# Order of two groups of VectorE work in one tick of a recommender kernel: four row weights and eight one-hots

### What is the reference?

```
cur  = [mat_table[mid], cat_table[cat]]                      # 512 x 128
hist = [mat_table[hist_mid], cat_table[hist_cat]]            # 512 x 200 x 128
z1   = sigmoid([cur, hist, cur - hist, cur * hist] @ w1 + b1)  # 256 wide
z2   = sigmoid(z1 @ w2 + b2)                                 # 128 wide
score = z2 @ w3 + b3, masked;  p = softmax(score over tokens)
pooled = sum over tokens of p * hist
out  = mlp([user, cur, pooled, ...])                         # 512 x 2, with batch norms
```

### Which lines change?

In each tick VectorE writes the four row weights before the eight one-hots of the tick. Before, it wrote them after the one-hots and, in every fourth tick, after the masked scores. The instructions, their operands and their waits are the same.

```diff
--- before.py
+++ after.py
@@ -1214,6 +1214,16 @@
                     wait(dve, exps_scaled, z.n + 1)
                     dve.nop(nofuse=True)
                     dve.transpose(weights[:, 0:width], exps[:, 0:width]).then_inc(weights_ready, 1)
+                z = t.ago(1)
+                if z.within:
+                    wait(dve, z1_done, M1 * (z.q - 1))
+                    if isinstance(z.q, int) and z.q == 0:
+                        dve.wait_ge(base_ready, 1)
+                    for g in range(G):
+                        last = dve.scalar_tensor_tensor(out=w_row[:, z.two, g, :], in0=w_prod,
+                                                        scalar=cur_t[:, bass.ds(z.row(g), 1)],
+                                                        in1=ps_base[:, 0:H1], op0=ALU.mult, op1=ALU.add)
+                    last.then_inc(w_row_ready, 1)
                 if t.within:
                     count = t.products()
                     wait(dve, cats_done, t.q - 1)
@@ -1246,16 +1256,6 @@
                                              in1=mask_term[:, 0:width], scale=-1.0, scalar=CLAMP,
                                              op0=ALU.add, op1=ALU.min,
                                              accum_out=neg_max[:, :]).then_inc(neg_scores_ready, 1)
-                z = t.ago(1)
-                if z.within:
-                    wait(dve, z1_done, M1 * (z.q - 1))
-                    if isinstance(z.q, int) and z.q == 0:
-                        dve.wait_ge(base_ready, 1)
-                    for g in range(G):
-                        last = dve.scalar_tensor_tensor(out=w_row[:, z.two, g, :], in0=w_prod,
-                                                        scalar=cur_t[:, bass.ds(z.row(g), 1)],
-                                                        in1=ps_base[:, 0:H1], op0=ALU.mult, op1=ALU.add)
-                    last.then_inc(w_row_ready, 1)
                 z = t.ago(9)
                 if z.a == 0 and z.within:
                     wait(dve, rows_flipped, z.n + 1)
```

### What does the profiler show before the change?

How to read it: one execution, slowest core, us unless ns; L and a number is a source line. 1 busy time by engine, 2 the same in 40 slices (tenths; PEclk the granted TensorE clock), 3 DMA queues, 4 the chain that set the end, 5 groups by cost and what they waited for, 6 DMA issues and landing times.

```text
span 829.5 us, 20564 instructions
## 1 busy us (share of the span) xinstructions
PE 787.8 (95%) x7316; PEld 620.4 (75%) x7316; DVE 630.7 (76%) x2164; ACT 446.3 (54%) x1475; POOL 583.9 (70%) x666
## 2 busy tenths in 40 slices
PE   3479999999999999999999999999999999999998
PEld 2257778787878788788788788888788888777733
DVE  6599999857767877777777877877777877777545
ACT  4236555536545565555655655555555555665612
POOL 6577777777777777777777777777777777777300
PEclk9999999999999999999999999999999999999999
DMA  7333333323553333323333333333523333232100
GB/s 167 46 42 40 39 38 40 39 34 38 36 44 40 41 36 38 37 36 41 39 41 40 40 40 40 40 36 34 38 39 41 40 40 41 39 41 27 17 1 1
DMA packets 44435, 32.90 MB, mean 40 GB/s; under 512 B 16922, under 2 KB 33958, under 8 KB 44326
## 3 DMA queue, kind: packets, MB, share of 16 engines
q0 software_dynamic: 19072, 19.57, 26.9%
q1 hardware_dynamic: 25110, 11.53, 6.0%
q10 hardware_dynamic: 144, 0.41, 0.2%
HBM read 31.33 MB, written 0.14 MB: 38 GB/s over the span
## 4 chain that ended last, share of the span: by engine, by line
PE 71%; POOL 17%; issue 6%; DVE 3%; DMA 2%; ACT 1%; DVEq 0%; POOLq 0%
PE ps_z L651 21%; PE ps_z L699 18%; POOL hist L509 16%; PE ps_hist L712 15%; PE ps_hist L679 6%; PE ps_soft L663 4%; PE ps_pool L690 3%; DMA hist<-in_L_rec_mat_table,idx_ring 2%; PE ps_z L610 2%; PE ps_pool L706 0%; DVE key L1152 0%; PE ps_z L627 0%; PE ps_z L845 0%; ACT mask_term L1017 0%; PE ps_hist L777 0%
## 5 line engine op out<-in xcount | busy, mean ns | idle before, releaser
L509 POOL DMA_INDIRECT hist<-in_L_rec_mat_table,idx_ring x416 | 399.5, 960 | 133.7 <-issue 126.5
L923 ACT ACTIVATE t<-ps_z,z_bias 128x102 f32<-128x102 f32 (+12 forms) x1024 | 258.3, 364 | 194.4 <-PE ps_z L651 194.4
L651 PE MATMUL ps_z<-hist_t,w_row 128*128 128x102 f32 (+12 forms) x2048 | 250.6, 275 | 1.2 <-DVE w_row L1255 1.0
L651 PEld LDWEIGHTS ps_z<-hist_t,w_row 128*128 128x128 f32 x2048 | 238.8, 192 | 2.3 <-issue 2.1
L1226 DVE TENSOR_SCALAR one_hot<-cat_rows,cat_id 125x256 bf16<-125x256 f16 (+1 forms) x1024 | 214.1, 298 | 4.2 <-DMA cat_rows<-cat_slots 4.2
L1255 DVE SCALAR_TENSOR_TENSOR w_row<-w_raw,cur_t,ps_z 128x256 f32<-128x256 f32 x512 | 210.9, 473 | 0.0
L699 PE MATMUL ps_z<-t,w_sb 128*128 128x403 f32 (+3 forms) x512 | 204.8, 523 | 0.0
L712 PEld LDWEIGHTS ps_hist<-cat_part,one_hot 125*128 125x128 bf16 x1984 | 168.3, 99 | 47.3 <-issue 41.1
L509 POOL DMA_INDIRECT hist<-in_L_rec_cat_table,idx_ring x168 | 164.2, 977 | 51.2 <-issue 51.2
L712 PE MATMUL ps_hist<-cat_part,one_hot 125*128 125x192 bf16 x1984 | 185.2, 246 | 5.5 <-ACT hist_t L934 3.1
L1198 DVE TENSOR_REDUCE hist<-ps_hist 128x128 f32<-128x384 f32 (+1 forms) x128 | 69.7, 544 | 114.6 <-PE ps_hist L712 114.2
(11 more groups left out here) (174 smaller groups left out, 365.7 us busy)
## 6 DMA issues: line engine op xcount, KB each, us to landing
cat_rows<-cat_slots SPq DMA_DIRECT2D x31, 250.0 KB
hist<-in_L_rec_mat_table,idx_ring POOLq DMA_INDIRECT x416, 3.5
hist<-in_L_rec_cat_table,idx_ring POOLq DMA_INDIRECT x168, 3.6
mw<-in_L_rec_mlp_w SPq DMA_DIRECT2D x1, 768.0 KB
w_raw<-in_L_rec_lau_w SPq DMA_DIRECT2D x1, 512.0 KB, 5.6
mw<-in_L_rec_mlp_w SPq DMA_DIRECT2D x1, 512.0 KB
tok_raw<-in_r_mask ACTq DMA_DIRECT2D x1, 400.0 KB, 3.2
tok_raw<-in_r_historical_mid SPq DMA_DIRECT2D x1, 400.0 KB, 4.5
```

What stands on the lines that cost most here:

```text
L509: pool.indirect_dma_start(dst, None, table[:, :], bass.IndirectOffsetOnAxis(idx, axis=0)).then_inc(done, 16)
L651: last = pe.matmul(ps_z1[0][m][:, at:at + width], w_row[:, z.two, g, m * P:(m + 1) * P], hist_t[:, z.pair, g, first:first + width], start= ...
L923: last = act.activation(t1[:, z.two, m, at:at + width], ps_z1[0][m][:, at:at + width], ACT.Tanh, scale=0.5, bias=z1_bias[:, m, bass.ds(z.r ...
```

### How fast was the old version?

| what | value |
|---|---|
| time, median of 3 (lowest to highest) | 829.58 us (829.49 to 830.45) |
| the profiled execution: its time, and its span | 831.28 us, 829.5 us |
| TensorE matmul, busy in the span | 787.8 us (95%) |
| VectorE | 630.7 us (76%) |
| GpSimd | 583.9 us (70%) |
| ScalarE | 446.3 us (54%) |
| mean granted TensorE clock | 0.998 of full speed |

### What was predicted before the run?

TensorE was taken as the bound, with about 1 us to win; 0.65 + 2 x 0.15 = 0.95 us lost per unit, times 26 units, gives 25 us, hence 854 us, range 842 to 864 us.

### Faster or slower?

Run time went up by 1.9%.

| | before | after |
|---|---|---|
| time, median (lowest to highest), measured side by side | 830.02 us (829.49 to 832.23) | 846.09 us (845.64 to 846.45) |
| span of the profiled execution | 829.5 us | 844.2 us |
| TensorE matmul, busy | 787.8 us (95%) | 791.6 us (94%) |
| VectorE, busy | 630.7 us | 631.0 us |

The ratio is 1.0187, with a 95% interval of 1.0173 to 1.0202: the change made the kernel slower by 15.5 us (14.4 to 16.8); the two medians differ by 16.1 us. The work is the same; what grew is mainly the time in which TensorE waits for the one-hots.

A forecast was written before the change was run, and what follows sets the result against it.

The forecast's parts named there:

- What bounds the kernel: Whole kernel: TensorE, 787.8 us of work in 829.5 us, is the bound; writing weights earlier wins back about one microsecond.
- The cause: VectorE's swapped pair in each tick: one-hots, wanted in the same tick, come second and end where the weights ended.
- The loss of that tick: Tick with softmax weights, once per four: one-hots 0.45 us late plus about 0.2 us hand-over, so 0.65 us.
- Two further ticks of four, 0.15 us each: Two ticks per unit without softmax weights or flip of pooled rows: category matmuls some 0.15 us late in each.
- The count of 26 units: About 26 of 32 units have both products per tick and softmax weights; at 0.95 us each, 25 us.
- The way to the other side: Shorter hand-over and first ticks, profiting from early weights, swallow the lateness; only the 1.0 us wait goes: 828.5 us; faster 0.03.
- no lost time is regained: Every tick: VectorE begins by waiting for the category matmuls, so lost time stays lost; no size given.

### Why was the prediction right in direction and cause, and its loss half as large again as the measured one?

The prediction was 854 us, against 829.6 us before; measured were 846.09 us. (A tick is the work on four rows, a unit is four ticks, and the first tick of each unit also makes softmax weights.)

**What bounds the kernel: right.** It said that TensorE is the bound and that earlier row weights can win back about 1 us. The waits of the first layer for row weights went from 1.0 us to 0.0 us. Two waits for gathers, 2.7 us together in the profile before, are gone as well; the prediction had no such term, and early row weights are not shown to be the reason.

**The cause: right.** It said that the eight one-hots, needed in the same tick, now end where the row weights ended, and that this is too late in the one tick of four that also makes the softmax weights. This is the main cause of the measured 15.5 us: with the row weights in front in that tick alone the kernel lost 13.7 us (11.6 to 15.9), and with them in front in all the other ticks it lost 2.0 us (0.8 to 3.2). In the steady units that tick grew from 6.39 to 6.96 us. There the one-hots used to end 1.11 us before the category matmuls began (402.25 against 403.36 us). With four row weights in front they ended 1.61 us later, counted from the start of the sum in the same tick, and the hand-over from VectorE to TensorE took 0.06 us: 1.61 - 1.11 + 0.06 = 0.56 us were lost in the tick shown. With two of the four in front the one-hots ended 0.81 us later, which fits; the tick stayed at 6.38 us, and the kernel was only 1.2 us (0.2 to 2.2) slower.

**The loss of that tick: nearly right.** The prediction put it at 0.65 us, of which 0.2 us were an estimate for the signal and a weight load; the mean is 0.57 us. The hand-over is shorter than estimated: after one-hots that ended at 409.79 us the load began at 409.84 us and the matmuls at 409.85 us. The one-hots in turn ended 0.05 us later than forecast (5.36 us after the start of the sum, for 5.31 us): 0.45 + 0.05 + 0.06 = 0.56 us.

**Two further ticks of four, 0.15 us each: wrong.** This is the step that made the sum too large, by 26 x 0.30 = 7.8 us. Measured were 0.00 us (5.46 us before and after) and 0.01 us (5.33 and 5.34 us). The prediction found 0.04 us between the one-hots and the category matmuls in the third tick, charged its 0.2 us on top, and took the same for the fourth tick. The kernel before, third tick:

```profile
388.19 1.73 DVE L1226 TENSOR_SCALAR one_hot<-cat_rows,cat_id 125x256 bf16<-125x256 f16 x8
...
391.27 0.10 PEld L712 LDWEIGHTS ps_hist<-cat_part,one_hot 125*128 125x128 bf16 x1 [0.26 <-issue]
```

The first weight load began at 391.27 us, 0.25 us before the category matmuls at 391.52 us, and under the last matmuls of the second layer, which end at 391.68 us as the profile models it. A hand-over could thus use up this lead without moving a matmul; after the change the load comes 0.06 us ahead of the matmuls (397.38 and 397.44 us) instead of 0.25 us. The Trainium skill, "Perfetto Trace Analysis", section "Tensor Engine Instruction (MATMUL, LD_WEIGHTS)", says that TensorE's execution queue can pull a weight load ahead of matmuls in flight, and that the end of a matmul in the profile is an estimate. The trace agrees with the first: 391.27 us lies before 391.68 us, so far as that estimate holds. Besides, the one-hots of that tick took 1.73 us in the kernel before and 1.65 us after, so they ended a little earlier than forecast, 0.11 us before the matmuls (397.33 and 397.44 us). A hand-over of 0.06 us, as measured in the tick with softmax weights, fits into that; one of 0.2 us would not have.

In the fourth tick the room was larger to begin with, which the prediction did not read. The kernel after:

```profile
401.00 1.66 DVE L1236 TENSOR_SCALAR one_hot<-cat_rows,cat_id 125x256 bf16<-125x256 f16 x8
...
402.90 1.49 PE L712 MATMUL ps_hist<-cat_part,one_hot 125*128 125x192 bf16 x16
```

The one-hots end at 402.66 us, 0.24 us before the matmuls. Nor are the two groups neighbours there in the kernel before: the masked scores stand between them, and after the change they follow both.

**The count of 26 units: near enough.** 26 x 0.57 = 14.8 us would have been the sum with the right terms, against 15.5 us measured. In the trace, units 8 to 27 lost 11.6 us, the last four ticks of the kind, whose one-hots are half as wide, 1.3 us, and the units before unit 8 1.8 us net.

**The way to the other side** was that the first ticks and a short hand-over swallow the lateness. The hand-over is short, 0.06 us instead of 0.2 us, and in two ticks of four nothing was lost. Of the lateness of the first ticks a part went, against the prediction's remark that no lost time is regained: by unit 7 the kernel after was 5.2 us behind, and in that unit it won back 3.4 us, because there the kernel before had waited 1.67 us for a gather and then run four matmuls at half the clock, in 3.01 us instead of 1.58 us. With the row weights in front in the first 30 ticks alone, a lateness of 4.4 us by unit 7 ended as 2.7 us (1.4 to 3.8). How much of this is the swallowing of a wait and how much an accident of the profiled execution stays open: with the row weights in front in all ticks but those with softmax weights, a lateness of 0.65 us at that tick went with no wait either. It was never enough to cancel 15.5 us.

### What carries over to other kernels?

Of two groups of work on one engine, the one that another engine needs first goes first; swapping them moves the first consumer by the length of the group put in front, less the room between the end of the work and its use, plus the hand-over, here 0.06 us. Read that room in each kind of tick by itself, here 1.1 us in one tick of four and 1.6 to 1.9 us in the others, because a mean over ticks hides the one that is short of it. Where the consumer is TensorE, measure to the first matmul that has to wait, not to the weight load: the loads showed 63.9 us of waiting, the matmuls 18.9 us. Compare its start with that in the kernel before, too: in one tick 0.40 us of idle time stood for 0.56 us lost.

### What did the runs show that was not expected?

TensorE's clock fell from 2.4 to 1.2 GHz for a short stretch in places that differ from kernel to kernel. In the kernel before it fell in unit 7, right after TensorE had waited 1.67 us for a gather (granted 0.74 of full speed from 228.00 to 234.50 us), and cost 1.72 us; in the kernel after it fell at the first category product, after a wait of 3.5 us (granted 0.57 from 43.00 to 47.00 us), where 16 matmuls took 2.51 us instead of 1.49 us. The kernel before waited 2.4 us at that place, and its 16 matmuls took 1.48 us. A difference of a microsecond or two between two traces can be such a stretch and has to be taken out before a wait is blamed.

The gathers that GpSimd issues may be close behind TensorE as a second bound. The kernel with the row weights in front in all ticks but those with softmax weights was 3.0 us ahead of the profile of the kernel before up to the last two units, and gave back 2.4 us there, mostly in these waits (the waits of its transposes over the whole span: total us, times, longest us):

```profile
PE ps_hist L679 <- DMA hist<-in_L_rec_mat_table,idx_ring: 2.2, 3, 1.4
```

But the lead alone does not set such a wait: with two of the four row weights in front in the ticks with softmax weights, the kernel was only 0.6 us ahead there and gave back 2.2 us. Why the gathers came late in these two is open. After the change the transposes waited for no gather at all.
